# A graph attention layer on one core: the rows' dot products shared between VectorE and TensorE in the preparation, with three row buffers and x loaded first

### What is the reference?

```python
# x, h0: 8192 x 256; adj: 8192 x 8192 of 0/1; a: 512 x 1; temp: 5
h = maximum(layernorm(x), 0)
feat_1 = h @ a[:256];  feat_2 = h @ a[256:]
att = where(adj > 0, leaky_relu(feat_1 + feat_2.T, 0.2), -9e15)
U = softmax(att, axis=1);  P = 0.5 * U
prop_u = U @ h
rowsum = sum(U * P, axis=1);  coe = sigmoid(temp)
# feat: prop_u and h mixed by rowsum and coe[2], then shrunk by 1e-6
# out: x + a mix of feat, U @ feat, rowsum and h0 by coe
```

### Which lines change?

Of each group, VectorE forms the dot products of blocks 0 to 3 as before. Blocks 4 to 7 go to TensorE: eight transposes of 128x128 into PSUM in two batches, two ScalarE copies of 128x512 to SBUF, and eight matmuls with two columns of a; VectorE copies the eight resulting columns back beside the rows. There are three h buffers, each with a semaphore of its own that ScalarE waits on directly for the store. The first two groups of x are issued before the constants and the diagonal of adj, and the gates (coe, one_m, one_c0) are computed behind the preparation. The fold of tile 0 follows group 6 in TensorE's order. A semaphore of a later stage is replaced by a drain that signals itself.

```diff
@@ -67,6 +67,7 @@
         a_row = sb("a_row", [P, 2 * F])
+        a_col = sb("a_col", [P, F // P, 2])
         temp_b = sb("temp_b", [P, 5])
...
@@ -105,7 +106,9 @@
         HO = 2 * GT * F
-        H = R[:, HO:HO + 2 * GT * AUG].rearrange("p (u b f) -> p u b f", u=2, b=GT)
+        NH = 3
+        H = R[:, HO:HO + NH * GT * AUG].rearrange("p (u b f) -> p u b f", u=NH, b=GT)
+        GS = GT // 2
 
...
@@ -191,6 +194,7 @@
         HT0 = XHO[:, 2, 1]
+        HTB = [KB[:, 1], KB[:, 0]]
         VAL = sb("VAL", [P, K])
...
@@ -261,10 +265,11 @@
         h_made = sem("h_made")
-        h_done = [sem(f"h_done{u}") for u in range(2)]
-        h_stored = [sem(f"h_stored{u}") for u in range(2)]
-        h_free = [sem(f"h_free{u}") for u in range(2)]
-        pads_set = sem("pads_set")
+        h_done = [sem(f"h_done{u}") for u in range(NH)]
+        h_stored = [sem(f"h_stored{u}") for u in range(NH)]
+        h_turned = sem("h_turned")
+        h_copied = sem("h_copied")
+        dots_made = sem("dots_made")
         prep_step = sem("prep_step")
...
@@ -317,13 +322,19 @@
 
+        def uses(u):
+            return (NG + NH - 1 - u) // NH
+
         def prepare_sync(sp):
-            sp.dma_start(SELF[:], adj.rearrange("a b -> (a b)")[0:N * N:N + 1].rearrange("(t p) -> p t", p=P), allow_slow_non_contiguous=True).then_inc(diag_loaded, 16)
-            sp.dma_start(a_row[:], a.rearrange("f one -> one f").broadcast_to([P, 2 * F])).then_inc(consts_loaded, 16)
-            sp.dma_start(temp_b[:], temp.rearrange("(one k) -> one k", one=1).broadcast_to([P, 5])).then_inc(consts_loaded, 16)
             for g in range(NG):
-                sp.wait_ge(x_free[g % 2], g // 2 + 1)
+                at_least(sp, x_free[g % 2], g // 2)
                 sp.dma_start(X[:, g % 2], x_g[g]).then_inc(x_loaded[g % 2], 16)
+                if g == 1:
+                    sp.dma_start(a_row[:], a.rearrange("f one -> one f").broadcast_to([P, 2 * F])).then_inc(consts_loaded, 16)
+                    for k in range(2):
+                        sp.dma_start(a_col[:, :, k], a[(1 - k) * F:(2 - k) * F].rearrange("(c p) one -> p (c one)", p=P), allow_slow_non_contiguous=True).then_inc(consts_loaded, 16)
+                    sp.dma_start(temp_b[:], temp.rearrange("(one k) -> one k", one=1).broadcast_to([P, 5])).then_inc(consts_loaded, 16)
+                    sp.dma_start(SELF[:], adj.rearrange("a b -> (a b)")[0:N * N:N + 1].rearrange("(t p) -> p t", p=P), allow_slow_non_contiguous=True).then_inc(diag_loaded, 16)
                 if g in (3, 4):
...
@@ -335,8 +346,8 @@
             nc.gpsimd.memset(zeros[:], 0.0)
-            nc.gpsimd.memset(H[:, :, :, F + 2:AUG], 0.0).then_inc(pads_set, 1)
-            nc.gpsimd.memset(R[:, HO + 2 * GT * AUG:], 0.0)
+            nc.gpsimd.memset(H[:, :, :, F + 2:AUG], 0.0).then_inc(tri_set, 1)
+            nc.gpsimd.memset(R[:, HO + NH * GT * AUG:], 0.0)
             nc.gpsimd.memset(ONES_K[:], 1.0)
...
@@ -372,49 +383,72 @@
             pool.wait_ge(ident_made, 1)
             nc.gpsimd.affine_select(out=ident[:], in_=ident[:], compare_op=ALU.not_equal, fill=1.0, base=0,
                                     pattern=[[-1, P]], channel_multiplier=1).then_inc(ident_made, 1)
-            for u in range(2):
-                pool.sem_inc(h_free[u], 1)
-            with pool.Fori(0, NG // 2) as q:
-                for u in range(2):
-                    pool.wait_ge(h_done[u], q + 1)
-                    pool.dma_start(haug_g[bass.ds(2 * q + u, 1)].rearrange("g p b f -> (g p) b f"), H[:, u]).then_inc(h_stored[u], 16)
-                for u in range(2):
-                    pool.wait_ge(h_stored[u], 16 * q + 16)
-                    pool.sem_inc(h_free[u], 1)
+            for g in range(NG):
+                u = g % NH
+                pool.wait_ge(h_done[u], g // NH + 1)
+                pool.dma_start(haug_g[g], H[:, u]).then_inc(h_stored[u], 16)
+            for u in range(NH):
+                pool.wait_ge(h_stored[u], 16 * uses(u))
 
         def prepare_scalar(act):
-            act.wait_ge(consts_loaded, 32)
-            nc.scalar.activation(coe[:], temp_b[:], ACT.Exp, scale=-1.0).then_inc(exp_made, 1)
-            for u in range(2):
-                act.sem_inc(x_free[u], 1)
+            def roots(g):
+                act.wait_ge(var_ready, g + 1)
+                nc.scalar.activation(sm[:, g % 2, 1], sm[:, g % 2, 0], ACT.Sqrt).then_inc(sqrt_made, 1)
+
+            roots(0)
             for g in range(NG):
-                u = g % 2
-                act.wait_ge(var_ready, g + 1)
-                nc.scalar.activation(sm[:, u, 1], sm[:, u, 0], ACT.Sqrt).then_inc(sqrt_made, 1)
+                u, v = g % 2, g % NH
                 act.wait_ge(norm_ready, g + 1)
-                act.wait_ge(h_free[u], g // 2 + 1)
+                at_least(act, h_stored[v], 16 * (g // NH))
                 for b in range(GT):
-                    ins = nc.scalar.activation(H[:, u, b, 0:F], X[:, u, b], ACT.Relu,
+                    ins = nc.scalar.activation(H[:, v, b, 0:F], X[:, u, b], ACT.Relu,
                                                bias=sm[:, u, 5, b:b + 1], scale=sm[:, u, 4, b:b + 1])
                 ins.then_inc(h_made, 1)
                 act.drain().then_inc(x_free[u], 1)
+                if g + 1 < NG:
+                    roots(g + 1)
+                for c in (2 * g, 2 * g + 1):
+                    act.wait_ge(h_turned, c + 1)
+                    at_least(act, dots_made, c - 1)
+                    if c == 1:
+                        act.wait_ge(fold_set, 1)
+                    nc.scalar.copy(HTB[c % 2], BUILD[c % 2]).then_inc(h_copied, 1)
                 if g == 4:
-                    act.wait_ge(tri_set, 1)
+                    act.wait_ge(tri_set, 2)
                     act.wait_ge(drop_set, 1)
                 if g in (4, 5):
                     signs(act, 0, 0, 0, g - 4)
                 if g >= 6:
                     act.wait_ge(mask_loaded[g - 6], 16)
                     nc.scalar.activation(MASK0[g - 6], W2[:, 1, half(g - 6)], ACT.Sign, scale=2.0 ** 100, bias=ABOVE[:]).then_inc(mask_ready, 1)
+            act.wait_ge(consts_loaded, 64)
+            nc.scalar.activation(coe[:], temp_b[:], ACT.Exp, scale=-1.0).then_inc(exp_made, 1)
 
         def prepare_tensor(pe):
             pe.wait_ge(ident_made, 2)
-            pe.wait_ge(tri_set, 1)
+            pe.wait_ge(tri_set, 2)
             pe.wait_ge(fold_set, 1)
-            fold(pe, 0, 0, 0, 0, NB)
+            pe.wait_ge(consts_loaded, 64)
+            for g in range(NG):
+                v = g % NH
+                pe.wait_ge(h_made, g + 1)
+                for c in (2 * g, 2 * g + 1):
+                    at_least(pe, h_copied, c - 1)
+                    for i in range(4):
+                        b, k = GS + c % 2 * 2 + i // 2, i % 2
+                        ins = nc.tensor.transpose(BUILD[c % 2][:, i * P:(i + 1) * P], H[:, v, b, k * P:(k + 1) * P], ident[:])
+                    ins.then_inc(h_turned, 1)
+                for c in (2 * g, 2 * g + 1):
+                    pe.wait_ge(h_copied, c + 1)
+                    for i in range(4):
+                        at, k = 2 * (c % 2 * 2 + i // 2), i % 2
+                        ins = nc.tensor.matmul(ACCS[g % 2][:, at:at + 2], HTB[c % 2][:, i * P:(i + 1) * P], a_col[:, k], start=k == 0, stop=k == 1)
+                    ins.then_inc(dots_made, 1)
+                if g == 6:
+                    fold(pe, 0, 0, 0, 0, NB)
 
         def prepare_vector(dve):
-            step = Steps(dve, prep_step, 0, 4 + 10 * NG)
+            step = Steps(dve, prep_step, 0, 10 * NG)
 
             def stats(g):
                 u = g % 2
...
@@ -443,24 +477,22 @@
 
-            def dots(g, b0, b1):
-                u = g % 2
-                if b0 == 0:
-                    dve.wait_ge(h_made, g + 1)
-                else:
-                    step.need()
-                for b in range(b0, b1):
+            def dots(g):
+                dve.wait_ge(h_made, g + 1)
+                for b in range(GS):
                     for k, (col, w) in enumerate(((COL_F1, a_row[:, 0:F]), (COL_F2, a_row[:, F:2 * F]))):
-                        ins = nc.vector.scalar_tensor_tensor(jnk[:, 2 * (b - b0) + k], H[:, u, b, 0:F], 1.0, w, ALU.mult, ALU.mult,
-                                                             accum_out=H[:, u, b, col:col + 1])
-                if b1 < GT:
-                    step.mark(ins)
-                else:
-                    step(ins)
-                    nc.vector.tensor_copy(F1[:, g * GT:(g + 1) * GT], H[:, u, :, COL_F1])
-                    nc.vector.tensor_copy(F2[:, g * GT:(g + 1) * GT], H[:, u, :, COL_F2]).then_inc(h_done[u], 1)
-
-            dve.wait_ge(pads_set, 1)
+                        ins = nc.vector.scalar_tensor_tensor(jnk[:, 2 * b + k], H[:, g % NH, b, 0:F], 1.0, w, ALU.mult, ALU.mult,
+                                                             accum_out=H[:, g % NH, b, col:col + 1])
```

(57 more changed lines are left out.)

### What did one profiled run look like?

The page is one execution under the profiler, slowest core; times in us unless marked ns, Lnnn a source line. Parts: engine busy times, 40 slices in busy tenths (PEclk is TensorE's granted clock), DMA queues, the critical chain, the costliest instruction groups (busy, mean ns, idle before and its releaser), DMA issues. The chain is left out here.

```text
span 1456.3 us, 27535 instructions
## 1 busy us (share of the span) xinstructions
PE 896.0 (62%) x3370; PEld 529.5 (36%) x3433; DVE 958.6 (66%) x5347; ACT 854.0 (59%) x1817; POOL 588.7 (40%) x644
## 2 busy tenths in 40 slices
PE   0013766777766767666776776776625655666676
PEld 0000244444443434333333433333314444544443
DVE  5887756768888877888888888887750122333444
ACT  3274576778888888888788788887230222121111
POOL 2002515444343233222212222221227777777775
PEclk9975678889999988998788778877656788788899
DMA  4879798789999999999999999997234566677886
GB/s 95 323 258 328 261 408 298 300 339 364 390 381 371 385 370 368 370 381 385 353 367 356 364 370 363 351 378 281 70 110 122 153 173 195 202 212 228 239 260 211
DMA packets 151277, 427.22 MB, mean 293 GB/s; under 512 B 30333, under 2 KB 112907, under 8 KB 134726
## 3 DMA queue, kind: packets, MB, share of 16 engines
q1 hardware_dynamic: 121084, 349.00, 64.5%
q0 software_dynamic: 30160, 77.90, 17.5%
HBM read 401.31 MB, written 33.90 MB: 299 GB/s over the span
## 5 line engine op out<-in xcount | busy, mean ns | idle before, releaser
L299 ACT ACTIVATE SG<-W,ABOVE 128x4096 bf16<-128x4096 f32 x126 | 466.9, 3706 | 64.8 <-DVE cnt L906 59.5
L587 POOL DMA_INDIRECT R<-haug_d,IDS x228 | 230.6, 1012 | 619.6 <-issue 619.6
L311 PE MATMUL TP<-SG,FOLD 128*128 128x512 bf16 x1004 | 308.2, 450 | 69.6 <-ACT SG L299 64.9
L629 ACT ACTIVATE DG<-ident,WSR 128x128 f32<-128x128 f32 x228 | 75.0, 391 | 312.0 <-PE ACC L643 289.6
L1528 DVE SCALAR_TENSOR_TENSOR W<-ACC,SELF,W 128x256 f32<-128x256 f32 x63 | 30.5, 484 | 241.3 <-PE ACC L643 241.2
L311 PEld LDWEIGHTS TP<-SG,FOLD 128*128 128x128 bf16 x1008 | 115.2, 123 | 182.4 <-ACT SG L299 65.9
L638 PE MATMUL ACC<-R,DG 128*128 128x256 f32 x538 | 180.7, 484 | 0.0
L637 PE MATMUL ACC<-XHO,ZB 128*128 128x256 bf16 x127 | 39.9, 314 | 204.3 <-DMA R<-feat_d,IDT 77.7
L638 PEld LDWEIGHTS ACC<-R,DG 128*128 128x128 f32 x538 | 119.6, 238 | 19.7 <-issue 0.3
L587 POOL DMA_INDIRECT R<-feat_d,IDR x115 | 110.3, 959 | 35.0 <-issue 33.8
L587 POOL DMA_INDIRECT W<-feat_d,IDR x113 | 107.5, 952 | 34.4 <-issue 33.2
(11 more groups left out here) (276 smaller groups left out, 2127.2 us busy)
## 6 DMA issues: line engine op xcount, KB each, us to landing
W<-in_adj_dram SPq DMA_DIRECT2D x128, 2048.0 KB, 10.3
haug_d<-R POOLq DMA_DIRECT2D x8, 1056.0 KB, 8.4
HTS<-haug_d SPq DMA_DIRECT2D x64, 132.0 KB
R<-in_x_dram SPq DMA_DIRECT2D x8, 1024.0 KB, 5.9
feat_d<-FTS SPq DMA_DIRECT2D x64, 128.0 KB, 1.7
W<-in_x_dram SPq DMA_DIRECT2D x64, 128.0 KB
W<-in_L_gnn_h_dram SPq DMA_DIRECT2D x64, 128.0 KB
W<-feat_d SPq DMA_DIRECT2D x64, 128.0 KB
```

Of the source, the lines that this page charges most:

```text
L299: nc.scalar.activation(SG[:, u, half(h)], W2[:, u, half(h)], ACT.Sign, scale=2.0 ** 100, bias=ABOVE[:], accum_out=DEG[:, u, h:h + 1]).then ...
L311: nc.tensor.matmul(KP[u], FOLD[:, b], SG[:, u, b * FW:(b + 1) * FW], start=False, stop=False)
L587: pool.indirect_dma_start(out=g[:, k, 0:w], out_offset=None, in_=table, in_offset=bass.IndirectOffsetOnAxis(ap=ids[:, k:k + 1], axis=0), * ...
L629: nc.scalar.mul(DG[:, u, k], ident[:], weights[:, k:k + 1])
```

### How fast was the old version?

| | before |
|---|---|
| median of three runs | 1456.82 us |
| profiled execution, span | 1456.3 us |
| PE, DVE, ACT, POOL busy | 896.0, 958.6, 854.0, 588.7 us |
| 0 to 120 us: PE, DVE, ACT, POOL busy | 8.16, 88.90, 54.23, 14.89 us |
| 0 to 120 us: PE clock granted, DMA busy share | 0.88, 0.70 |
| 160 to 860 us: PE, DVE, ACT, POOL busy | 493.52, 549.07, 562.56, 231.97 us |
| 160 to 860 us: PE clock granted, DMA busy share | 0.85, 0.94 |
| load of one group of x (1024 KB), issue to landing, median | 5.9 us |
| sign of half a tile (L299, 128x4096) on ScalarE, mean | 3706 ns |
| f32 weight load of 128x128 (L638) on TensorE, mean | 238 ns |

### Did it help?

Run time went down by 1.4%.

| | before | after |
|---|---|---|
| median | 1457.38 us (4 runs, 1456.39 to 1460.58) | 1437.52 us (4 runs, 1435.92 to 1438.33) |
| profiled execution, span | 1456.3 us | 1436.7 us |
| ratio after / before, 95% interval | | 0.9861 (0.9839 to 0.9882) |

The kernel is 19.9 us faster, well inside the predicted range. The stations on the way from the preparation into the main loop tell where this arises and where part of it is lost. They are starts in the timelines, except the second, which is the end of the last copy, and the last.

The account below looks back on a forecast made before the run. The serial preparation loop, ending at 116.8 us, holds up everything after it. Overlapping savings of 9, 25 and 23 us, rebuilt as a new loop, end it about 22 us earlier: 1456.8 - 22 = 1435 us, range 1424 to 1448.

Parts of the forecast that it names:

- The first load starts earlier: 9 us: Start of the preparation: first statistics should begin near 7 us, a load of 5.9 us after the start, instead of 16.1: 9 us.
- The three waits for stores, 25 us at most, vanish with three buffers: ScalarE in the preparation: its three waits for stores of a whole buffer pair, 25.2 us, vanish with three buffers.
- Half of the dot products leave VectorE: 23 us: VectorE in the preparation: half of its 45.5 us of dot products go, 23 us, overlapping the other savings.
- The reload of x into two buffers holds the new loop: Preparation loop: Relu ends, x loads in 6 to 8 us, then statistics, dots, norm, Relu; about 19.5 us for two groups.
- 4 us for that stretch of ScalarE: ScalarE, groups 4 to 7: two copies of 0.69 us a group beside signs of 3.7 us add some 4 us.
- the other chain: Preparation loop: Relu, reload of x, statistics, other group's dots and columns, norm, Relu; about 19.5 us for two groups.
- TensorE's small operations stay under the period: TensorE in the preparation: 16 small operations a group, a quarter of a us each, stay under the loop's period.
- The end of the preparation at 94 to 95 us: End of the preparation: eighth Relu ends near 90 us and F2 stands at 94 to 95, against 116.8 before.
- the round that the forecast built: Preparation loop through two x buffers, from Relu through load, statistics, dots and norm to Relu: about 19.5 us for two groups.
- The whole shift is kept behind it: Behind the preparation: order unchanged, DMA queues 0.94 busy, so the whole shift of about 22 us is kept.
- The 22 us forecast for the preparation: Preparation: its end, F2's last column, was to come about 22 us earlier.
- The way to the other side, a lower clock in the main loop: Main loop: clock falls from 0.85 to 0.78, matmuls lengthen by 44 us, kernel about 1457 us; slower by over 0.2%: 0.03.

### Why was the prediction right, and which steps of it were not?

The main cause of the 19.9 us is twofold, and neither half is TensorE. Loading x ahead of the constants is worth 9.5 us at the end of the preparation: with all dot products on VectorE the last column of F2 stood at 95.76 us with x first and at 105.28 us with x late, 1434.9 against 1444.65 us for the kernel. The other half is the new release of the row buffers with two smaller moves: with x late and all dot products on VectorE the last column came at 105.28 us where it stood at 116.95 before, 11.7 us earlier, and the kernel took 1444.65 against 1457.79 us. ScalarE now waits directly for the store of the one buffer that it needs, and GpSimd issues each store 0.3 us after the group's last column. Before, GpSimd released the first buffer of a pair only after it had issued the second store, and its own stores landed late: three Relus began 6.9, 4.7 and 3.9 us after their norms stood. The smaller moves are the next group's square root ahead of the signs and the gates behind the preparation. No run separated these parts. By the idle times of VectorE that vanished, the release is 6.7 us of the 11.7 (VectorE stood 8.4 us for Relu before and 1.7 us then), the root 2.9 and the gates about 1. TensorE's share ends the preparation 2.7 us earlier (95.76 against 93.10 us) and the third row buffer adds nothing to that by itself (95.58 with two, 95.76 with three); neither shows at the first score, which came at 111.9 to 112.3 us with both and at 111.9 without.

- **The first load starts earlier: 9 us.** Right; the first statistics began at 6.89 instead of 16.13 us, and the shift stayed.
- **The three waits for stores, 25 us at most, vanish with three buffers.** They vanished, but not by the third buffer: with two buffers, direct waits and all dot products on VectorE no Relu waited for a store either. They were also misread: they were not waits for the stores of a whole pair, as the first Relu of the three began 2.9 us before the second store of its pair landed. GpSimd had to issue the second store, which needs the next group's dot products, before it released the first buffer; this accounts for 3.7 us behind the norm in each of the three, and the late landing of the buffer's own store made up most of the other 4.3 us. And they were worth much less than 25.2 us. Of these, 9.8 us ScalarE would have stood for the norm anyway, and VectorE stood only 8.4 us for Relu, of which 1.7 us remained.
- **Half of the dot products leave VectorE: 23 us.** The instructions went (45.5 us became 22.8), but the Relus of groups 0 and 7 lie 70.1 us apart after the change and 71.4 us with all the dot products on VectorE. Freed, VectorE waited for x (9.1 us) and for Relu (7.3 us). The forecast reckoned with such waits, as it built the new loop rather than adding up the terms.
- **The reload of x into two buffers holds the new loop.** This step missed. A third buffer for x removed its waits, and the last column came 0.5 us earlier: Relu then waited 7.4 us for stores, and in groups 5 and 6 ScalarE with Relu, root, two copies and a sign is busy for all but 1.2 us of the 10.2 us of a group. A group took 10.2 us there with two buffers for x and with three. I had counted 4 us for that stretch of ScalarE and took the other chain as the one that mattered.
- **TensorE's small operations stay under the period.** Right: the transposes and the two-column matmuls kept it busy for 2.0 and 3.6 us a group, 5.5 us where 4 were reckoned.
- **The end of the preparation at 94 to 95 us.** Right in size, 93.1, and in part by luck: the round that the forecast built is not the one that holds the loop alone, and without TensorE's share, a term of 23 us, the end would have been 95.8.
- **The whole shift is kept behind it.** This step missed: of 23.85 us 4.5 were given back. At ScalarE 2.1 us went, of which VectorE made good 0.6: F2 was ready and transposed, but the second mask sign ended only at 94.34 us, and behind it came the table load for Exp that the change had moved there. 3.1 us went in the small store of F2's parts, which took 10.0 us instead of 6.9 behind two large stores 1.2 us apart. With those stores 8.6 us apart it took 7.7 us, and the first score came 1.7 to 2.1 us earlier, by two profiles of the changed kernel. The 22 us forecast for the preparation were 2 us too few and the loss of nothing 4.5 us too little; the two errors partly cancel, and the gain came out at 19.9 us.
- **The way to the other side, a lower clock in the main loop.** It did not come: the granted clock from 160 to 860 us was 0.88 after 0.85, and from the first score to the end the two kernels take the same time (1324.7 us before, 1324.4 us after). That agreement is closer than the noise: kernels that differ only in the preparation took 1320.6 to 1325.3 us for this part.

What stays open is whether TensorE's share is worth anything with the last stores spread out. The run with the columns of group 6 taken early points to 2 us, too little for its twelve-microsecond interval. Open too is how the 11.7 us divide between the direct wait, the sooner stores and the square root.

### What carries over to other kernels?

Before moving work off a busy engine, ask how long the engine that takes the results needs for its own round: here 22 us less work on VectorE bought 3 us of the preparation and nothing at the first score, since ScalarE was busy for all but 1.2 us of a group of 10.2 us and the buffers for x and for the rows were waited for in turn. Let the engine that needs a buffer wait for that buffer's own transfer before adding a buffer: here the release ran through a third engine, behind the next store's issue, and held Relu 3.7 us each time, and the third buffer bought nothing. And when a stage ends sooner, look at the first small transfer behind it: it now meets the stage's own last stores.

### What did the runs show of the hardware?

The small store, 48 KB, took 6.9 us to land before the change, 10.0 after it, 8.7 with all dot products on VectorE and 7.7 with the last large stores 8.6 us apart. In all eight profiles it landed within 0.8 us behind the last large store (1056 KB), which had been issued 2 to 4 us ahead of it and took 9 to 14 us itself; the program has no wait of the one for the other. The large stores of the preparation took 5 to 13 us by their neighbours: 6.1 to 7.7 us for the first seven of each kernel with all dot products on VectorE. In the 20 us from the first score on TensorE's granted clock was 0.50 (the level of 1.2 GHz) both before and after the change. Between 20 and 90 us TensorE was busy for 42.81 us after the change at a granted clock of 1.00, and for 3.82 us before it at 0.98; the added work neither cost clock nor brought any for the stage that follows, ahead of which TensorE stands idle from 93.6 to 110.65 us in the kernel after.
